# VectorE's comparisons for selected rows, from three rows of 171 to one contiguous run of 512

### What is the reference?

```python
src, dst = (edge_index[0], edge_index[1])
w = jax.nn.silu(rbf @ We1 + be1) @ We2 + be2
m = w * (h[src] @ Wlin)
agg = jax.ops.segment_sum(m, dst, num_segments=h.shape[0])
out = jax.nn.silu(agg @ Wn1 + bn1) @ Wn2 + bn2
return h + out          # then: layernorm(x + this)
```

### What does the change do?

The 512 source numbers lie in one contiguous run of `src_bc`, and one DMA in place of two brings them there. A comparison reads these 512 and writes 512 contiguous results, in place of 3 rows of 171 (with a gap of one number between rows) to a run of 513. The matmuls read the same 512 results as before. The memset of the one number of padding is gone.

```diff
-    PICK_ROW = -(-PICK_COLS // 3)
-    PICK_PAD = 3 * PICK_ROW
...
-        src_bc = sb("src_bc", [P, 3, PICK_ROW + 1], I32)
-        hot_ring = sb("hot_ring", [P, RING, PICK_PAD], F32R)
+        src_bc = sb("src_bc", [P, PICK_COLS], I32)
+        hot_ring = sb("hot_ring", [P, RING, PICK_COLS], F32R)
...
             def load_picks(it):
-                row = picked_src[it, :]
-                if PICK_COLS == PICK_PAD:
...
-                else:
-                    sp.dma_start(src_bc[:, 0:2, 0:PICK_ROW],
-                                 row[0:2 * PICK_ROW].rearrange("(r c) -> r c", r=2).partition_broadcast(P))\
-                      .then_inc(src_loaded, 16)
-                    sp.dma_start(src_bc[:, 2, 0:PICK_COLS - 2 * PICK_ROW],
-                                 row[2 * PICK_ROW:PICK_COLS].partition_broadcast(P)).then_inc(src_loaded, 16)
+                sp.dma_start(src_bc[:, :], picked_src[it, :].partition_broadcast(P)).then_inc(src_loaded, 16)
...
-                    hot = hot_ring[:, b % RING, 0:PICK_COLS]
+                    hot = hot_ring[:, b % RING, :]
...
-            if PICK_PAD > PICK_COLS:
-                dve.memset(src_bc[:, 2, PICK_COLS - 2 * PICK_ROW:PICK_ROW], 0)
...
-                    dve.wait_ge(src_loaded, it * 32 + 32)
+                    dve.wait_ge(src_loaded, it * 16 + 16)
...
-                    dve.tensor_scalar(hot_ring[:, b % RING, :], src_bc[:, :, 0:PICK_ROW], node_id[:, b:b + 1], None,
+                    dve.tensor_scalar(hot_ring[:, b % RING, :], src_bc[:, :], node_id[:, b:b + 1], None,
                                       ALU.is_equal).then_inc(hot_ready, 1)
```

More of the change, by code:

```diff
@@ L326, in load_picks @@
             def load_picks(it):
-                row = picked_src[it, :]
-                if PICK_COLS == PICK_PAD:
-                    sp.dma_start(src_bc[:, :, 0:PICK_ROW],
-                                 row.rearrange("(r c) -> r c", r=3).partition_broadcast(P)).then_inc(src_loaded, 32)
-                else:
-                    sp.dma_start(src_bc[:, 0:2, 0:PICK_ROW],
-                                 row[0:2 * PICK_ROW].rearrange("(r c) -> r c", r=2).partition_broadcast(P))\
-                      .then_inc(src_loaded, 16)
-                    sp.dma_start(src_bc[:, 2, 0:PICK_COLS - 2 * PICK_ROW],
-                                 row[2 * PICK_ROW:PICK_COLS].partition_broadcast(P)).then_inc(src_loaded, 16)
+                sp.dma_start(src_bc[:, :], picked_src[it, :].partition_broadcast(P)).then_inc(src_loaded, 16)
             table = hl_table.rearrange("(p b) h -> p (b h)", p=P)
```

### Where does the old version spend its time?

One profiled execution on the slowest core, in us unless ns is written; L12 is line 12 of the kernel. 1 busy time (PEld: TensorE's weight loads), 2 busy tenths in 40 slices (PEclk: granted clock), 3 DMA queues, 4 the chain that ended last, 5 costly groups with the idle time before them and its releaser, 6 DMA issues.

```text
span 1925.2 us, 40803 instructions
## 1 busy us (share of the span) xinstructions
PE 1798.5 (93%) x11882; PEld 1271.9 (66%) x12066; DVE 1530.7 (80%) x3016; ACT 445.2 (23%) x932; POOL 1412.5 (73%) x1489
## 2 busy tenths in 40 slices
PE   2979999999999989999999999989999999999995
PEld 2656666666666666666666666666676666666664
DVE  2888888888888878888888888878888888877883
ACT  2212222122222232222222222232221222222222
POOL 4777777777777777777777777776777777776773
PEclk7989999999999999999999999999999999999998
DMA  9423333233333233323333323333332332333231
GB/s 202 152 80 83 88 91 85 81 91 86 86 92 90 81 96 87 92 80 92 91 81 90 92 80 86 91 91 87 93 90 78 87 92 80 91 92 93 81 87 40
DMA packets 99965, 174.49 MB, mean 91 GB/s; under 512 B 46017, under 2 KB 59591, under 8 KB 99783
## 3 DMA queue, kind: packets, MB, share of 16 engines
q0 software_dynamic: 47360, 97.09, 19.2%
q1 hardware_dynamic: 47020, 73.38, 13.1%
q10 hardware_dynamic: 5531, 3.35, 0.9%
HBM read 167.28 MB, written 6.49 MB: 90 GB/s over the span
## 4 chain that ended last, share of the span: by engine, by line
PE 92%; issue 3%; ACT 2%; DVE 2%; DMA 1%; SPq 1%; DVEq 0%; ACTq 0%
PE pick_ps L601 24%; PE w_ps L549 20%; PE pick_ps L603 20%; PE h_ps L560 11%; PE part_ps L578 7%; PE w_ps L547 4%; PE agg_ps L588 3%; PE pick_ps L611 1%; ACT pick_sb L482 1%; DMA bn_sb<-in_bn 1%; PE h_ps L651 1%; DVE stats L824 0%; DVE hl_y L819 0%; PE h_ps L536 0%; PE w_ps L536 0%
## 5 line engine op out<-in xcount | busy, mean ns | idle before, releaser
L407 POOL DMA_INDIRECT hl_src<-hl_table,idx_sb x1480 | 1406.3, 950 | 486.3 <-issue 425.9
L781 DVE TENSOR_SCALAR hot_ring<-src_bc,node_id 128x513 fp32r<-128x513 int32 x1617 | 1088.7, 740 | 1.5 <-issue 0.3
L601 PE MATMUL pick_ps<-hot_ring,hl_hi 128*128 128x512 f32 x1617 | 719.7, 445 | 0.0
L603 PE MATMUL pick_ps<-hot_ring,hl_lo 128*128 128x512 f32 x1617 | 640.1, 396 | 0.0
L549 PE MATMUL w_ps<-We_sb,h_sb 128*128 128x128 f32 x3224 | 427.8, 276 | 32.8 <-issue 28.0
L601 PEld LDWEIGHTS pick_ps<-hot_ring,hl_hi 128*128 128x128 f32 x1617 | 305.0, 189 | 215.3 <-DVE hot_ring L781 174.7
L549 PEld LDWEIGHTS w_ps<-We_sb,h_sb 128*128 128x128 f32 x3224 | 430.3, 194 | 11.0
L486 ACT ACTIVATE part_sb<-part_ps 128x128 f32<-128x128 f32 x403 | 111.7, 277 | 1126.2 <-PE part_ps L578 1104.1
L603 PEld LDWEIGHTS pick_ps<-hot_ring,hl_lo 128*128 128x128 f32 x1617 | 307.8, 190 | 28.8
L795 DVE TENSOR_TENSOR msg_sb<-w_ps,hl_src 128x512 f32<-128x512 f32 x403 | 274.8, 682 | 52.1 <-ACT hl_src L475 46.2
L463 ACT ACTIVATE h_sb<-h_ps,be_sb 128x512 f32<-128x512 f32 x403 | 275.8, 685 | 168.7 <-PE h_ps L560 168.7
(11 more groups left out here) (73 smaller groups left out, 249.4 us busy)
## 6 DMA issues: line engine op xcount, KB each, us to landing
rbf_sb<-in_rbfT SPq DMA_DIRECT2D x101, 512.0 KB, 3.5
hl_src<-hl_table,idx_sb POOLq DMA_INDIRECT x1480
src_bc<-picked_src SPq DMA_DIRECT2D x33, 171.0 KB
xT_sb<-in_xT SPq DMA_DIRECT2D x7, 448.0 KB, 5.8
hl_y<-in_x_rows SPq DMA_DIRECT2D x1, 3136.0 KB, 11.4
hl_table<-hl_y SPq DMA_DIRECT2D x12, 256.0 KB, 2.7
src_bc<-picked_src SPq DMA_DIRECT2D x33, 85.0 KB
idx_sb<-in_srcT SPq DMA_DIRECT2D x101, 8.0 KB
```

Of the source, the lines that this page charges most:

```text
L407: pool.indirect_dma_start(hl_src[:, out_slot, t * H:(t + 1) * H], None, hl_table[:, :], bass.IndirectOffsetOnAxis(ap=slot_tile, axis=0)).t ...
L601: pe.matmul(pick_ps[:, 0:PICK_COLS], hl_hi[:, b * H:(b + 1) * H], hot, start=(b == 0), stop=False)
L603: pe.matmul(pick_ps[:, 0:PICK_COLS], hl_lo[:, b * H:(b + 1) * H], hot, start=False, stop=(b == NBLK - 1)).then_inc(hot_used, 1)
L781: dve.tensor_scalar(hot_ring[:, b % RING, :], src_bc[:, :, 0:PICK_ROW], node_id[:, b:b + 1], None, ALU.is_equal).then_inc(hot_ready, 1)
```

### How long did it take before?

| | before |
|---|---|
| median of 3 runs | 1929.12 us (1928.62 to 1929.15) |
| profiled execution, and its span | 1926.98 us, 1925.2 us |
| TensorE busy | 1798.5 us (93%) |
| VectorE busy | 1530.7 us (80%) |
| GpSimd busy | 1412.5 us (73%) |
| ScalarE busy | 445.2 us (23%) |
| mean granted clock of TensorE | 0.98 of full speed |
| chain that ended last, by engine | PE 92%, issue 3%, ACT 2%, DVE 2% |

### What happened to the run time?

Change in run time: +5.5%.

The kernel after takes 2037.13 us (median of 4 runs, 2034.64 to 2037.94) against 1928.9 us before (1928.62 to 1929.15): a ratio of 1.0552, 95% interval 1.054 to 1.0565.

A forecast was written before the change was run, and what follows sets the result against it. TensorE ends the chain, but GpSimd's gathers leave almost no room, so longer gathers move the end. 1929 us + 118 for held-up gathers - 15 from slack gives 2030 us, range 1965 to 2085.

The forecast's parts named there:

- GpSimd has almost no room beside TensorE: GpSimd's loop: gathers and issue, 1406.3 + 425.9 = 1832 us of a 1925 us span; waits for slots only 36.6 us.
- The comparison takes about 0.47 us: VectorE's comparison: from 740 ns to about 0.43 us for 512 numbers, about 0.47 us with the per-partition number read.
- VectorE loses some 430 us, off the path: VectorE's comparisons: shorter ones remove some 430 us of its work, which does not lie on the path.
- A gather loses 0.08 us on average: GpSimd's gathers: comparisons that hold them up cost 0.08 us each on average, 1480 times, 118 us.
- forecast 0.4: Loop on VectorE: 1617 comparisons of 0.47 us each fill about 0.4 of it, where a beginning gather meets one.
- The 0.2 us in that step: GpSimd's gathers: one that begins in a comparison loses 0.2 us on average.
- The two stray gathers: Gathers of 109.03 and 113.79 before the change: 1.33 and 1.07 us, held until about 0.14 us before their overlap ended.
- Some 15 us are won from the slack: GpSimd's 36.6 us of waits for slots: TensorE's picks starting earlier win some 15 us, 36 at most.
- The way to the other side: Gathers mostly begin between comparisons or slip in without loss, TensorE stops waiting: about 1900 us; chance of faster 0.09.

### Why was the prediction right?

**The main cause.** A comparison that reads its 512 numbers as one contiguous run is faster, 487 in place of 740 ns, but a gather that GpSimd begins while it runs is held up. The mean gather grew from 950 to 1031 ns; 1480 gathers make 119 us, and GpSimd had next to no time to spare. The kernel went from 1928.9 to 2037.13 us. Four things show that it is this and no other part of the change:

- Of the 501 gathers that began while one of the new comparisons ran, 500 took over 0.97 us; of the 859 that began while one of the old comparisons ran, none did.
- With only the gap of one number between the rows of source numbers taken out, and both DMAs, the 513 numbers and the ring left as they were, the comparison took 488 ns, the gather 1034 ns and the kernel 2037.67 us.
- With comparisons cut to 255 numbers in the old three rows, 471 ns each and so even shorter than the new ones, the gather stayed at 951 ns and the kernel took 1915.98 us. TensorE's mean granted clock was 0.969 in that run, below the 0.973 after the change (0.98 before), so the clock does not explain the loss.
- With half of the gathers left out, the new comparisons made the kernel faster, 1815.24 us against 1922.68 us with the old ones, though the mean gather was still lengthened (1019 against 951 ns).

**The steps.**

- *GpSimd has almost no room beside TensorE.* Right, and it decided the case. The chain of waits gave 92% to TensorE, and GpSimd was busy for only 73% of the span; but 1406 us of gathers and 426 us of issue between them made 1832 us, and it waited for free slots for 37 us in all. After the change that wait is 5.5 us. GpSimd's share of busy time leaves its issue out, so it read as idle what was not.
- *The comparison takes about 0.47 us.* It took 487 ns. This came from comparisons elsewhere in the trace of the kernel before that ran on contiguous int32 numbers, at 0.53 ns for each more, where the old form took 1.04 ns ((740 - 471) / (513 - 255)). That slope gives 0.43 us for 512; the 0.04 us added for the number of each partition stood on no row, and no run shows that this is what the remaining 0.06 us were. The Trainium skill, VectorE: DVE Perf Modes, section What auto-detection actually checks, has a faster mode for one SBUF source and an SBUF result when their outermost dimensions larger than one are both even or equal in size. The traces agree: 740 ns for 3 rows to a run of 513, and 488 ns once the rows touch and the trace records one run of 513 on either side.
- *VectorE loses some 430 us, off the path.* Slightly oversized: the comparisons' busy time fell by 406 us, from 1088.7 to 682.9 us. It was off the path only as long as the gathers set the pace: TensorE had waited 174.7 us for comparisons, and with half of the gathers left out the change won 107 us.
- *A gather loses 0.08 us on average.* It lost 0.081 us. Counted over the trace, 545 of 1480 gathers (0.37, forecast 0.4) took 0.97 to 2 us, where the undisturbed ones take 0.945; they lost 0.22 us each (forecast 0.2), and 545 x 0.22 = 120 us.
- *The 0.2 us in that step was partly luck.* The two stray gathers beside such comparisons gave a rule: a gather is held until about 0.14 us before the comparison ends. For gathers that begin evenly over 0.47 us that rule makes 0.12 us on average (0.33 x 0.33 / 2 / 0.47); 0.4 x 0.12 x 1480 is 71 us, and the sum would have been 1929 + 71 - 15 = 1985 us. The 0.2 us followed from no row. Gathers did not begin evenly: of the 501 that began while a comparison ran, 353 did so 0.10 to 0.15 us after its start, 0.36 us ahead of its end in the mean, and lost 0.27 us. The 89 that began in its first 0.1 us lost only 0.04 us, which the rule does not give, and the other 59 lost 0.25 us. Why they gather at that phase stays open.
- *Some 15 us are won from the slack.* With short comparisons that hold up nothing, 11 us were won, and then the gathers, each about 1.25 us with its issue, set the pace. After the change itself GpSimd's waits for slots fell by 31.1 us and its issue rose by 19.3 us, 12 us on balance.
- *The way to the other side*, gathers that begin between comparisons or slip in without loss, at about 1900 us, did not come: VectorE runs its comparisons back to back, five in 2.1 to 2.3 us in the timeline, and gathers of 1.25 us each often meet such a burst.

The Trainium skill, SBUF — State Buffer, section Who interferes with whom, says that VectorE in a faster mode that uses two ports and GpSimd exclude each other for a whole instruction, and that the later one blocks. The traces agree in that gathers that begin in a comparison are delayed (1.24 us in place of 0.94). They differ for a gather that was under way. Of those that began clear of comparisons, 67 that were met by one 0.10 to 0.35 us later and 37 that were met 0.55 to 0.95 us later took 0.944 us in the mean, as if alone; but the 26 met in their first 0.1 us lost 0.08 us in the mean, and the 25 met 0.35 to 0.55 us after their start lost 0.05. And of 1118 comparisons that began while a gather ran, only 70 took over 0.56 us. There the measurement decides: a gather is exposed in parts of its time, most of all at its start. That the port is what the gather lacks is the page's account; the runs here show the delay, and which form of the comparison causes it.

### What carries over to other kernels?

Before making a VectorE instruction faster, ask whether its faster form holds up GpSimd, and how much room GpSimd has: add the issue time between its gathers to their busy time, and look at what it waits for. A form that is slower for one engine can be the faster one for the kernel; here a gap of one number between rows was worth 5.5%. With half of the gathers left out the fast form won 5.6%, so the choice has to be made again when GpSimd gets room. The trace of before can show such a delay already: two gathers beside stray comparisons of the fast form did, though not how often gathers would meet one.

### What did the runs show of the hardware that was not expected?

With the gap gone, 3 rows of 171 that touch, written to a run of 513, take 488 ns like one run of 512 (487 ns). The instruction in the trace has one run of 513 as its source there, and 3 rows of 171 with the gap: rows that touch had become one run. And the hold seems to go both ways: after the change 70 comparisons took over 0.56 us against a median of 0.48, and all of them began 0.46 to 0.63 us after the start of a gather; before, no comparison took over 0.76 us against a median of 0.74.
